# Threshold tiles on GpSimd: two instructions of 512 target nodes in place of one of 1024

## The diff under test

Each GpSimd threshold tile is written by two instructions, the first for target nodes 0 to 511 and the second for 512 to 1023. Both add one to the tile counter, so the two places that wait for the counter wait for twice the number.

```diff
+    PIECES = 2
...
-                        sp.wait_ge(gen_pool, count(pool_tiles, n - 1, 2 * q + 1))
+                        sp.wait_ge(gen_pool, PIECES * count(pool_tiles, n - 1, 2 * q + 1))
...
                 for j in range(T - pool_tiles(b)[h], T):
-                    pool.tensor_scalar(gu8[:, h % NG, j, :], s1bc[:, h, :], BIG, bigs2[p][:, j, h:h + 1],
-                                       ALU.mult, ALU.add).then_inc(gen_pool, 1)
+                    for c in range(PIECES):
+                        w = slice(c * (N // PIECES), (c + 1) * (N // PIECES))
+                        pool.tensor_scalar(gu8[:, h % NG, j, w], s1bc[:, h, w], BIG, bigs2[p][:, j, h:h + 1],
+                                           ALU.mult, ALU.add).then_inc(gen_pool, 1)
...
-                    dve.wait_ge(gen_pool, count(pool_tiles, b, h))
+                    dve.wait_ge(gen_pool, PIECES * count(pool_tiles, b, h))
```

## The program it belongs to

```python
h = jnp.maximum(_layernorm(x, axis=-1), 0.0)
Wh = (h @ W).reshape(Bx, Nx, H, HEAD_DIM)
s1 = jnp.einsum('bnhd,d->bnh', Wh, a1)
s2 = jnp.einsum('bnhd,d->bnh', Wh, a2)
e = s1[:, :, None, :] + s2[:, None, :, :] + edge_emb[edge_types]
e = jnp.where(e > 0, e, 0.2 * e)
e = jnp.where((adj == 0)[..., None], jnp.float32(-1000000000.0), e)
alpha = jax.nn.softmax(e, axis=2)
h = jnp.einsum('bijh,bjhd->bihd', alpha, Wh).reshape(Bx, Nx, OUT_F)
# layernorm of h with gamma and beta, then
x = x + jax.nn.elu(hn)
```

## Baseline

| what | value |
|---|---|
| time, median of 3 runs | 515.38 us (513.54 to 515.83) |
| time of the profiled execution | 514.41 us |
| its span | 512.6 us |
| VectorE (DVE) busy | 457.8 us, 89% |
| ScalarE (ACT) busy | 442.6 us, 86% |
| GpSimd (POOL) busy | 412.3 us, 80% |
| TensorE (PE) busy | 409.4 us, 80% |
| from 200 to 320 us: DVE, ACT, POOL, PE busy | 115.19, 113.20, 95.76, 98.56 us of 120 |
| AND waiting for a GpSimd tile, whole span | 7.0 us, 6 times |
| ScalarE waiting before its row copy `sT` | 16.0 us, 7 times |

### Profiler output for the unedited kernel

One profiled execution on the slowest core, in us unless ns is written; L12 is line 12 of the kernel. 1 busy time (PEld: TensorE's weight loads), 2 busy tenths in 40 slices (PEclk: granted clock), 3 DMA queues, 4 the chain that ended last, 5 costly groups with the idle time before them and its releaser, 6 DMA issues.

```text
span 512.6 us, 15680 instructions
## 1 busy us (share of the span) xinstructions
PE 409.4 (80%) x6560; PEld 398.1 (78%) x6560; DVE 457.8 (89%) x701; ACT 442.6 (86%) x539; POOL 412.3 (80%) x234
## 2 busy tenths in 40 slices
PE   7749899698978699777977879786987998768930
PEld 7639898698877699776976879786987898768930
DVE  4386989998999989999999999999899989996895
ACT  2399899999999899979999899998999999986202
POOL 3199999999997876978689577989999899999401
PEclk9668999988997889978999889989999898888975
DMA  7663769167413743256512863127612062200021
GB/s 135 167 252 31 118 200 196 43 60 238 161 43 61 115 202 124 86 49 168 194 49 84 85 248 125 43 51 91 244 74 85 4 248 83 82 2 3 1 84 41
DMA packets 14898, 55.99 MB, mean 109 GB/s; under 512 B 1648, under 2 KB 2544, under 8 KB 10736
## 3 DMA queue, kind: packets, MB, share of 16 engines
q1 hardware_dynamic: 12656, 46.62, 24.2%
q0 software_dynamic: 2176, 8.39, 16.8%
HBM read 75.71 MB, written 4.46 MB: 156 GB/s over the span
## 4 chain that ended last, share of the span: by engine, by line
DVE 41%; ACT 19%; issue 18%; PE 14%; POOL 5%; DVEq 1%; ACTq 0%; POOLq 0%
ACT g L602 15%; DVE g L729 11%; PE mps L527 8%; DVE sumg L733 7%; POOL g L388 4%; PE acc L506 3%; DVE xp L838 3%; DVE xp L841 2%; DVE stats L882 2%; DVE agg L875 2%; DVE summ L858 2%; PE acc L429 2%; DVE num L857 2%; ACT xn L636 2%; DVE summ L748 1%
## 5 line engine op out<-in xcount | busy, mean ns | idle before, releaser
L388 POOL TENSOR_SCALAR g<-s1bc,bigs 128x1024 uint8<-128x1024 f32 x164 | 350.4, 2136 | 40.7 <-PE acc L506 16.1
L602 ACT ACTIVATE g<-s1bc,bigs 128x1024 fp8e4<-128x1024 f32 x340 | 358.5, 1142 | 0.0
L506 PE MATMUL acc<-xp,g 128*128 128x102 bf16 x4096 | 215.7, 216 | 40.1 <-DVE sumg L733 21.5
L506 PEld LDWEIGHTS acc<-xp,g 128*128 128x128 fp8e4 x4096 | 209.4, 100 | 44.1 <-issue 43.5
L729 DVE TENSOR_TENSOR g<-g,mask 128x2048 uint32<-128x2048 uint32 x64 | 154.5, 2414 | 10.6 <-POOL g L388 7.0
L527 PE MATMUL mps<-xp,mask 128*128 128x136 bf16 x1536 | 127.3, 248 | 29.3 <-DVE summ L748 29.3
L527 PEld LDWEIGHTS mps<-xp,mask 128*128 128x128 fp8e4 x1536 | 122.2, 105 | 31.3 <-issue 31.2
L372 POOL TENSOR_TENSOR rs<-var,minus_half 128x8 f32<-128x8 f32 x16 | 40.0, 2498 | 44.1 <-DVE var L895 32.9
L733 DVE TENSOR_REDUCE sumg<-acc 128x272 f32<-128x816 f32 x64 | 63.8, 997 | 0.2
L644 ACT ACTIVATE agg<-agg,shift,rs 128x128 f32<-128x128 f32 x60 | 23.9, 484 | 24.5 <-POOL shift L376 24.5
L830 DVE TENSOR_TENSOR xp<-fps,xp 128x1024 f32<-128x1024 f32 x16 | 18.8, 1218 | 5.8 <-PE fps L493 5.6
(11 more groups left out here) (72 smaller groups left out, 290.4 us busy)
## 6 DMA issues: line engine op xcount, KB each, us to landing
s1bc<-s_rows SPq DMA_DIRECT2D x32, 1024.0 KB, 6.4
adj<-in_adj_dram POOLq DMA_DIRECT2D x8, 1024.0 KB, 13.9
x_res<-in_x_dram SPq DMA_DIRECT2D x9, 512.0 KB, 3.9
x_ln<-in_x_dram SPq DMA_DIRECT2D x7, 512.0 KB, 5.6
out_dram<-x_res SPq DMA_DIRECT2D x7, 512.0 KB, 2.8
out_dram<-x_res SPq DMA_DIRECT2D x2, 256.0 KB, 2.0
s_rows<-sT SPq DMA_DIRECT2D x8, 32.0 KB, 5.7
w_sb<-in_L_gnn_W_dram SPq DMA_DIRECT2D x1, 64.0 KB, 3.6
```

Of the source, the lines that this page charges most:

```text
L388: pool.tensor_scalar(gu8[:, h % NG, j, :], s1bc[:, h, :], BIG, bigs2[p][:, j, h:h + 1], ALU.mult, ALU.add).then_inc(gen_pool, 1)
L506: last = nc.tensor.matmul(acc[h % 2][:, t, 0:CP].rearrange("p (a c) -> p a c", a=PARTS), g8[:, h % NG, j, t * P:(t + 1) * P], xp16[p][:, j ...
L602: nc.scalar.activation(g8[:, h % NG, j, :], s1, ACT.Relu, bias=bigs2[p][:, j, h:h + 1], scale=BIG, saturate=False).then_inc(gen_act, 1)
```

## Expected

VectorE was taken to set the pace (115.19 of 120 us busy), ScalarE close behind. Half of the 11 us VectorE would get back was counted as kept: 515.4 - 5.5 = 510 us, range 499 to 521.

## Timing with the edit

The kernel now needs 8.9% more time.

The kernel became slower: 560.37 us (median of 4 runs, 560.0 to 562.06) against 514.68 us before (median of 4 runs, one more than in the table before, 513.54 to 515.83), a ratio of 1.0894 with a 95% interval of 1.0858 to 1.093. The profiled execution took 562.06 us, with a span of 560.2 us.

What follows compares the result with a forecast made beforehand.

Steps and rivals of the forecast that it cites:

- The length of half an instruction: GpSimd tiles: a half-length instruction would last about 0.58 us; 164 more instructions at some 0.06 us each add 10 us.
- Most falls into its idle time: GpSimd: of the 10 us for 164 more instructions, most would fall into time when GpSimd is idle.
- VectorE loses less to shorter GpSimd instructions: VectorE meeting a running tile: loss falls from at most 0.89 to about 0.35 us, returning 11 of about 18 us.
- The stretch with 3.1 us a tile would get longer: GpSimd slipping between VectorE operations: half a tile per turn lengthens the stretch, and the AND waits more than 7.0 us.
- The way to a slower kernel that the prediction allowed for: VectorE's ANDs wait for slow half tiles: 18 us over 8 batches, some 3 in the last, about 525 us; slower: 0.24.

## Looking back

### Why the prediction was wrong

The main cause: GpSimd ran out of time. GpSimd's tile instruction costs about a quarter of a microsecond that does not depend on its length, and a gap of 0.09 us behind it, and the change paid that 164 times more. The forecast had taken VectorE for the engine that sets the pace. In the 120 us from 200 to 320 us VectorE's busy time fell from 115.19 to 100.30 us while GpSimd's rose from 95.76 to 112.38 (the third and fifth pairs), the rest of it gaps between its 85 instructions:

```profile
200.00:320.00 120.00, 97.51 (x1570) 95.37 (x1567) 100.30 (x159) 103.95 (x124) 112.38 (x85) 0.87 0.35 100
```

An engine that had waited now set the pace, and 560.37 us came out where 510 had been forecast (499 to 521). Two runs show it. With two instructions a tile, but each cut to 288 of 512 nodes so that GpSimd's work per tile was that of before, the kernel took 501.15 us against 513.87 before. With one instruction a tile, but lengthened to 1468 columns so that the work was that of the changed kernel, it took 561.65 us.

- **The length of half an instruction: mis-sized, and the step that failed.** The prediction put it at 0.58 us, half of 1.108 and a little, and the 164 added instructions at 0.06 us each, 10 us. Measured were 0.690 us at the shortest. Two of them take 2 x 0.690 - 1.108 = 0.272 us more than one whole tile; with the gap it is 0.36 us per added instruction, 60 us in all, six times the term. The profile before had a row for it: the scaling by -1 of the inverse roots, a tensor_scalar on 8 columns, took 0.238 us at its shortest, so nearly all of it is the start. The row of the profile before, and the same row after (ns, min/median/max):

```profile
L374 POOL TENSOR_SCALAR nrs<-rs x16: 238/255/2320, 9.4 to 503.1; 128x8 f32<-128x8 f32 x16
...
L375 POOL TENSOR_SCALAR nrs<-rs x16: 240/464/1783, 9.3 to 550.6; 128x8 f32<-128x8 f32 x16
```

- **"Most falls into its idle time": wrong.** GpSimd had been busy for 412.3 us of 512.6, but its idle time in the loop was small. It had waited 16.1 us for the ring of `g` and 43.7 us before the inverse roots; of these 43.7, 21.1 came once, at the tail, and 1.58 and 3.78 before the first tile was begun. Three groups of waits of the kernel before (us in all, times, longest), the two waits at its start in its timeline (in brackets), and the wait at the tail after the change:

```profile
POOL rs L372 <- DVE var L895: 32.9, 6, 21.1
POOL g L388 <- PE acc L506: 16.1, 6, 3.6
POOL rs L372 <- DVE var L767: 10.8, 6, 3.8
...
7.51 1.77 POOL L372 TENSOR_TENSOR rs<-var,minus_half 128x8 f32<-128x8 f32 x1 [1.58 <-DVE var L767]
13.68 1.67 POOL L372 TENSOR_TENSOR rs<-var,minus_half 128x8 f32<-128x8 f32 x1 [3.78 <-DVE var L767]
...
POOL rs L373 <- DVE var L898: 15.6, 1, 15.6
```

  That leaves 16.1 + 43.7 - 21.1 - 5.4 = 33.3 us in the loop. The addition was 328 x 0.690 - 164 x 1.108 = 44.6 us at the shortest durations, 15.9 us of gaps between instructions (30.7 against 14.8), and 24.1 us in which instructions, once begun, were held up for longer in all (192.8 us beyond the shortest durations against 168.7), together 84.6. The difference is 51 us; the span gained 47.6, as the wait at the tail also shrank by 5.5 us (smaller terms make up the rest). The 24.1 us alone would have fitted: the kernel with pieces of 288 nodes was held up for as long (191.9 us against 192.8) and was fast.
- **VectorE loses less to shorter GpSimd instructions: right, and worth more than the 11 us claimed.** VectorE's busy time fell by 15.0 us in the changed kernel and by 26.2 in the one with pieces of 288 nodes. The sizes behind the 11 us were off both ways: the worst loss of VectorE's AND with the mask fell from 0.886 to 0.447 us, not to 0.35, and what VectorE met did not stay the same (the gamma product, 1221 ns in the mean before, took 1558). In the changed kernel none of it showed in the time, since the AND then waited for tiles, 73.8 us against 7.0. With pieces of 288 nodes the kernel took 12.7 us less than before, and in the steady loop ScalarE was busy without a break (120.00 of 120 us).
- **The stretch with 3.1 us a tile would get longer: right in direction, small in size.** Before, eight tiles in a row took 24.98 us; after, 15 tiles in a row took 48.13 us, 3.2 us each. What changed is that GpSimd no longer waited for anything in the loop.
- **The way to a slower kernel that the prediction allowed for: the right symptom with the wrong cause and price.** It had VectorE's ANDs waiting for half tiles that get through too slowly between VectorE's operations, at 525 us. The ANDs did wait, but the number of turns alone did not slow the kernel; the work did.

How a running GpSimd instruction holds up the AND can be read from four kernels: the one before, the changed one, and those with pieces of 288 and tiles of 1468 columns. At its longest the AND was over its shortest by 0.289, 0.447, 0.886 and 1.121 us where GpSimd's instructions took 0.496, 0.690, 1.108 and 1.483 us at their shortest: the loss grows with the length of what is running, and stays under it. The Trainium skill, SBUF — State Buffer, § Who interferes with whom and § Summary: rules for kernel authors, says that a VectorE instruction with two SBUF inputs contends with a GpSimd instruction that reads SBUF, and that the second to issue blocks fully until the first is done. For an AND behind a running GpSimd instruction the trace agrees, with the four losses above. For a GpSimd instruction that is itself held up it differs: by that rule an AND that is second to issue would have waited. Three rows of the changed kernel, one instruction each:

```profile
286.79 2.70 DVE L844 TENSOR_TENSOR xp<-xp 128x2176 f32<-128x2176 f32 x1
287.31 4.86 POOL L391 TENSOR_SCALAR g<-s1bc,bigs 128x512 uint8<-128x512 f32 x1
289.40 2.28 DVE L732 TENSOR_TENSOR g<-g,mask 128x2048 uint32<-128x2048 uint32 x1
```

The half tile began at 287.31 us, 2.09 us ahead of the AND, yet the AND was not held up (2.28 us, as at its shortest), and the half tile ended only after it, at 292.17 us. It took 4.17 us more than its 0.690, while two VectorE operations ran one right after the other.

### What to carry to other kernels

Before an instruction is split, read what it costs with almost no elements: the smallest instruction of the same kind and engine in the trace gives it (here 0.238 us for 8 columns), and it is paid, with the gap behind it, once per added piece. Then compare the sum with the idle time that the engine has inside the loop, without the waits at the two ends and not by its share of the span: an engine busy for 80% had 33 us to give here and was asked for 85. Shorter pieces did free the neighbour that waits for them, but that gain can be kept only where the split engine still keeps up.

### What the runs showed of the hardware

- A GpSimd tensor_scalar from f32 to uint8 on 128 partitions took 0.496, 0.690, 1.108 and 1.483 us at its shortest for 288, 512, 1024 and 1468 columns. That is (1483 - 496) / (1468 - 288) = 0.84 ns for a column and about 0.25 us that do not depend on the length. The Trainium skill, GPSIMD Engine Reference, § 3.1 Elementwise — side-by-side cycle accounting, states 1.03 cycles per element for its shortest loop bodies (k ≤ 2); at its 1.2 GHz that is an estimate of 0.86 ns, and the trace agrees with 0.84 ns.
- The time for which GpSimd's tile instructions were held up, their busy time less the shortest durations, was alike in three kernels whose instructions differ in number and length: 191.9 us for 328 pieces of 288 columns, 192.8 us for 328 of 512, and 432.9 - 164 x 1.483 = 189.7 us for 164 of 1468, in kernels of 501, 560 and 562 us. In the kernel before, with 164 of 1024, it was 168.7 us. Why it is so alike in the three was not tried.
